# Attention with a third score bank, and turned queries in the output's PSUM bank

### What does this kernel compute?

```python
xn = ln(x, g_norm)
q = (xn @ Wq).reshape(b, n, HEADS, DIM_HEAD).transpose(0, 2, 1, 3)
kv = xn @ Wkv
k, v = (kv[..., :DIM_HEAD], kv[..., DIM_HEAD:])
...
q = l2norm(q) * q_scale
k = l2norm(k) * k_scale
sim = jnp.einsum('bhid,bjd->bhij', q, k) * SCALE
...
sim = sim + attn_bias
sim = jnp.where(causal, neg, sim)
...
attn = jax.nn.softmax(sim, axis=-1)
out = jnp.einsum('bhij,bjd->bhid', attn, v)
out = out.transpose(0, 2, 1, 3).reshape(b, n, HEADS * DIM_HEAD)
return ln(out @ Wout, g_out)
```

### Which lines change?

`ps_qt` is no longer a bank of its own: it is the output's bank `ps_o`, read as float16. The freed bank becomes `ps_s[2]`, and score tile `i` goes to bank `i % 3`. The output product of a pair now waits for VectorE's copy of the turned queries of pair `p + 2` (`qa_ready`), and the turning of queries waits until the output that was last in the bank has been drained (`o_drained`). Of the first tiles of a pair, tile 0 takes the bank of the last pair's tile 6, tile 1 that of tile 7 and tile 2 that of tile 5. A product made once at the start moves from `ps_o` to `ps_pt[0]`.

```diff
--- before.py
+++ after.py
@@ -39,6 +39,7 @@
 HEADSLOTS = 4
 GROUPS = 5
 PSLOTS = 4
+SBANKS = 3
 
 S_AT = [P * t * (t + 1) // 2 for t in range(T)]
 S_N = [P * (t + 1) for t in range(T)]
@@ -288,11 +289,11 @@
         crs = sb("crs", [P, 2, 1])
         res = [sb(f"res{i}", [P, D]) for i in range(2)]
 
-        ps_s = [pb(f"ps_s{i}", [P, N]) for i in range(2)]
+        ps_s = [pb(f"ps_s{i}", [P, N]) for i in range(SBANKS)]
         ps_pt = [pb(f"ps_pt{i}", [P, N]) for i in range(2)]
         ps_o = pb("ps_o", [P, N])
         ps_g = [pb(f"ps_g{i}", [P, N]) for i in range(2)]
-        ps_qt = pb("ps_qt", [P, 2, N], F16)
+        ps_qt = ps_o[:, :].bitcast(F16).rearrange("p (a n) -> p a n", a=2)
 
 
         z = pr[:, :, :].rearrange("p a b -> p (a b)")[:, 0:T * D].rearrange("p (t d) -> p t d", t=T)
@@ -351,6 +352,12 @@
         def slot(p, h):
 
             return (2 * p + h) % HEADSLOTS
+
+        def score_before(i):
+
+            if i >= SBANKS:
+                return i - SBANKS
+            return max(j for j in range(2 * T) if j % SBANKS == i) - 2 * T
 
         def slot_free(n):
 
@@ -527,7 +534,7 @@
                 pe.wait_ge(stage_in[k % 2], 16 * (k // 2 + 1))
                 for a in range(2):
                     q = 2 * j + a
-                    mm = pe.matmul(ps_o[0:H, :], nv_blk[:, q, :], stage[k % 2][:, a * D:(a + 1) * D],
+                    mm = pe.matmul(ps_pt[0][0:H, :], nv_blk[:, q, :], stage[k % 2][:, a * D:(a + 1) * D],
                                    start=q == 0, stop=q == PAIRS - 1)
                 mm.then_inc(nvw_acc, 1)
 
@@ -592,6 +599,7 @@
                 c, h = p // (HC // 2), 2 * (p % (HC // 2))
                 pe.wait_ge(qn_ready, at(b, 2 * T, T * c + T))
                 wait(pe, qa_ready, at(b, PAIRS, p))
+                wait(pe, o_drained, at(b, PAIRS, p - 2))
                 for i in range(2):
                     for t in range(T):
                         mm = pe.transpose(ps_qt[:, i, t * P:(t + 1) * P], qn[c][:, t, h + i, :], ident16[:])
@@ -602,8 +610,8 @@
                 if i == 0:
                     pe.wait_ge(qb_ready, at(b, PAIRS, p + 1))
                     pe.wait_ge(kv_ready, at(b, 1, 1))
-                wait(pe, biased, at(b, 64, 8 * p + i - 1))
-                o = ps_s[i % 2][:, 0:S_N[t]]
+                wait(pe, biased, at(b, 64, 8 * p + score_before(i) + 1))
+                o = ps_s[i % SBANKS][:, 0:S_N[t]]
                 rows = slice(t * P, (t + 1) * P)
                 pe.matmul(o, qa[p % 2][:, h, rows], ka[:, 0:S_N[t]], start=True, stop=False)
                 pe.matmul(o, qb[p % 2][:, h, rows], kb[0:DH + 1, 0:S_N[t]], start=False, stop=True).then_inc(qk_ps, 1)
@@ -624,7 +632,10 @@
                 for m in range(max(0, n - 1), n + 1):
                     pe.wait_ge(pt_drained[m % 2], at(b, 20, m // 2 + 1))
                 if s == 0:
-                    wait(pe, o_drained, at(b, PAIRS, p))
+                    if pair(b, p + 2)[0] is not None:
+                        pe.wait_ge(qa_ready, at(pair(b, p + 2)[0], PAIRS, pair(b, p + 2)[1] + 1))
+                    else:
+                        wait(pe, o_drained, at(b, PAIRS, p))
                     if p == 0:
                         pe.wait_ge(v_ready, at(b, 1, 1))
                 for kb_, places in PV_SETS[s]:
@@ -806,8 +817,8 @@
                     hi_weights(KC + 4)
                     act.wait_ge(nvw_acc, PAIRS // 2)
                     act.wait_ge(zeros, 2)
-                    act.activation(nvw[0:H, :], ps_o[0:H, :], ACT.Copy)
-                    act.activation(nvw[2 * Q:2 * Q + H, :], ps_o[0:H, :], ACT.Copy).then_inc(nvw_hi_made, 1)
+                    act.activation(nvw[0:H, :], ps_pt[0][0:H, :], ACT.Copy)
+                    act.activation(nvw[2 * Q:2 * Q + H, :], ps_pt[0][0:H, :], ACT.Copy).then_inc(nvw_hi_made, 1)
                 for step, (what, i) in enumerate(ORDER):
                     if what == "qk" and fb is not None:
                         h, t = TILE_OF[i]
@@ -1174,7 +1185,7 @@
                     wait(dve, dn_ready, at(b, H, 2 * p - 2))
                 wait_apart(qk_ps, at(b, 64, 8 * p + i + 1))
                 off = (T - 1 - t) * P
-                dve.tensor_tensor_reduce(pr[:, s, S_AT[t]:S_AT[t] + S_N[t]], ps_s[i % 2][:, 0:S_N[t]],
+                dve.tensor_tensor_reduce(pr[:, s, S_AT[t]:S_AT[t] + S_N[t]], ps_s[i % SBANKS][:, 0:S_N[t]],
                                          tb[p % 2][:, h, off:off + S_N[t]], 1.0, nsn[:, t, 2 * p + h:2 * p + h + 1],
                                          ALU.add, ALU.min, mn[:, s, t:t + 1]).then_inc(biased, 1)
 
@@ -1199,7 +1210,7 @@
                 if is_first(b) and p == 0:
                     lo_weights(KC + 4)
                     dve.wait_ge(nvw_hi_made, 1)
-                    dve.tensor_tensor(nvw[Q:Q + H, :], ps_o[0:H, :], nvw[0:H, :].bitcast(F32), ALU.subtract).then_inc(weights, 1)
+                    dve.tensor_tensor(nvw[Q:Q + H, :], ps_pt[0][0:H, :], nvw[0:H, :].bitcast(F32), ALU.subtract).then_inc(weights, 1)
                 for step, (what, i) in enumerate(ORDER):
                     if what == "qk" and fb is not None:
                         add_bias(fb, fp, i)
@@ -1208,7 +1219,7 @@
                         if qp == 0:
                             settle_kv(qb_)
                         dve.wait_ge(qt_ps, at(qb_, PAIRS, qp + 1))
-                        dve.tensor_copy(qa[qp % 2][:], ps_qt[:]).then_inc(qa_ready, 1)
+                        dve.tensor_copy(qa[qp % 2][:], ps_qt).then_inc(qa_ready, 1)
                     if step == QB_AT and pair(b, p + 2)[0] is not None:
 
                         qb_, qp = pair(b, p + 2)
```

### What does the profiler show before the change?

How to read it: one execution, slowest core, us unless ns; L and a number is a source line. 1 busy time by engine, 2 the same in 40 slices (tenths; PEclk the granted TensorE clock), 3 DMA queues, 4 the chain that set the end, 5 groups by cost and what they waited for, 6 DMA issues and landing times.

```text
span 1389.2 us, 22329 instructions
## 1 busy us (share of the span) xinstructions
PE 1026.0 (74%) x5984; PEld 708.6 (51%) x5984; DVE 831.0 (60%) x2182; ACT 603.5 (43%) x1657; POOL 648.7 (47%) x1255
## 2 busy tenths in 40 slices
PE   1480000087989798989888889888988898889887
PEld 1250000045657565656665656565656575657556
DVE  6631000058675867586747775777566856685773
ACT  4230000046563655265525562556255625563670
POOL 4320000046563656265626564656455636563671
PEclk9795555569999999999998999999989999999999
DMA  4139988711112111211121111211121122112111
GB/s 155 40 23 27 29 31 34 67 61 47 31 62 67 56 32 62 79 46 32 62 78 47 32 52 50 85 32 54 50 75 39 31 69 62 56 31 69 54 46 46
DMA packets 39102, 72.89 MB, mean 52 GB/s; under 512 B 4904, under 2 KB 5424, under 8 KB 38960
## 3 DMA queue, kind: packets, MB, share of 16 engines
q1 hardware_dynamic: 38960, 71.20, 26.1%
HBM read 57.56 MB, written 13.63 MB: 51 GB/s over the span
## 4 chain that ended last, share of the span: by engine, by line
PE 38%; issue 15%; DVE 14%; POOL 13%; SPq 11%; ACT 4%; DMA 3%; DVEq 1%; POOLq 0%; ACTq 0%
PE ps_g L655 11%; SPq L436 11%; PE ps_g L546 8%; POOL pr L932 7%; PE ps_o L633 4%; PE ps_pt L618 4%; PE ps_s L608 3%; DVE pr L1177 3%; PE ps_s L609 2%; POOL rq L862 2%; DMA bias_table<-pr 2%; DVE qss L1109 2%; ACT qsq L786 2%; ACT pr L819 1%; PE ps_qt L597 1%
## 5 line engine op out<-in xcount | busy, mean ns | idle before, releaser
L819 ACT ACTIVATE pr<-pr,mn 128x512 f32<-128x512 f32 (+3 forms) x512 | 283.9, 555 | 292.5 <-DVE mn L1177 291.4
L932 POOL TENSOR_TENSOR pr<-pr,rr 128x128 f32<-128x128 f32 (+3 forms) x512 | 364.7, 744 | 0.0
L1177 DVE CUSTOM_DVE_ANT_0 pr<-ps_s,tb,nsn 128x512 f32<-128x512 f32 (+3 forms) x512 | 269.6, 546 | 137.1 <-PE ps_s L609 129.7
L608 PE MATMUL ps_s<-ka,qa 128*128 128x512 f16 (+3 forms) x512 | 164.8, 322 | 115.1 <-DVE mn L1177 88.8
L618 PE MATMUL ps_pt<-ident,pr 128*128 128x128 f32 x1280 | 206.5, 289 | 14.1 <-DVE pts L1222 9.9
L618 PEld LDWEIGHTS ps_pt<-ident,pr 128*128 128x128 f32 x1280 | 159.0, 150 | 33.6 <-issue 19.6
L862 POOL TENSOR_TENSOR rq<-qssg,half 128x8 f32<-128x8 f32 x64 | 106.8, 1669 | 139.0 <-DVE qssg L1112 139.0
L609 PE MATMUL ps_s<-kb,qb 65*128 65x512 f16 (+3 forms) x512 | 164.4, 321 | 0.0
L633 PE MATMUL ps_o<-pts,v 128*64 128x512 f32 (+3 forms) x1024 | 163.8, 452 | 0.0
L608 PEld LDWEIGHTS ps_s<-ka,qa 128*128 128x128 f16 x512 | 51.3, 100 | 207.1 <-DVE mn L1177 133.5
L842 ACT ACTIVATE pts<-ps_pt 128x512 f32<-128x512 f32 x192 | 112.2, 584 | 99.4 <-PE ps_o L633 96.6
(11 more groups left out here) (146 smaller groups left out, 1710.7 us busy)
## 6 DMA issues: line engine op xcount, KB each, us to landing
tb<-bias_table SPq DMA_DIRECT2D x64, 512.0 KB, 3.6
xs<-x SPq DMA_DIRECT2D x32, 256.0 KB, 4.3
res<-x SPq DMA_DIRECT2D x32, 256.0 KB, 3.3
out<-res SPq DMA_DIRECT2D x32, 256.0 KB, 2.0
bias_table<-pr SPq DMA_DIRECT2D x16, 320.0 KB, 37.9
pts<-L_cond_Wq SPq DMA_DIRECT2D x4, 512.0 KB, 5.6
pts<-L_cond_Wout SPq DMA_DIRECT2D x4, 512.0 KB, 4.1
qn<-L_cond_w SPq DMA_DIRECT2D x1, 1024.0 KB, 10.8
```

Source lines behind the costliest of these rows:

```text
L608: pe.matmul(o, qa[p % 2][:, h, rows], ka[:, 0:S_N[t]], start=True, stop=False)
L819: act.activation(e, e, ACT.Exp, bias=mn[:, s, t:t + 1], scale=-1.0, accum_out=rs[:, s, t:t + 1]).then_inc(exp_done, 1)
L932: m = pool.tensor_tensor(e, e, rr[:, s, t:t + 1].broadcast_to([P, S_N[t]]), ALU.mult)
L1177: dve.tensor_tensor_reduce(pr[:, s, S_AT[t]:S_AT[t] + S_N[t]], ps_s[i % 2][:, 0:S_N[t]], tb[p % 2][:, h, off:off + S_N[t]], 1.0, nsn[:, t, ...
```

### How fast was the old version?

| what | before |
|---|---|
| time, median of 3 runs | 1388.64 us (1387.47 to 1389.9) |
| span of the profiled execution | 1389.2 us |
| TensorE matmul busy | 1026.0 us (74%) |
| VectorE busy | 831.0 us (60%) |
| GpSimd busy | 648.7 us (47%) |
| ScalarE busy | 603.5 us (43%) |
| idle of TensorE before the first score matmul (line 608) | 115.1 us, of it 88.8 us for VectorE |
| idle of VectorE before it reads a score tile (line 1177) | 137.1 us, of it 129.7 us for TensorE |

### Did it help?

Run time went up by 2.2%.

The changed kernel takes 1419.29 us (median of four runs, 1416.16 to 1422.3), the kernel before 1388.06 us in the same session: 1.022 times as long, 95% interval 1.0197 to 1.0242, or 31 us more. The profiled executions span 1414.4 us against 1389.2 us, 25.2 us more.

What follows compares the result with a forecast made beforehand. The prediction took TensorE and VectorE to pace each other where the change acts. Its sum, 1388.6 - 22 + 22 + 15, gave about 1403 us, lowered to 1400 us for the clock, with a range of 1372 to 1424 us.

Steps and rivals of the forecast that it cites:

- the new wait: At the output product: it may start only when VectorE has done all eight tiles and copied the turned queries.
- The early score waits go, and half of their 43 us comes back as time: minus 22 us.: TensorE's score-tile waits early in a pair, some 43 us, are removed; half counted as gain, minus 22 us.
- the late score waits: Waits at a pair's last score tile, half of those looked at: removing them brings little, as TensorE reaches the next wait sooner.
- the strongest way to the other side: Removing early score stops moves whole pairs forward: all 43 us return, the clock holds, near 1372 us; faster had chance 0.30.
- A batch's start costs 2.1 us, seven times: plus 15 us.: At a batch's start VectorE settles keys before the copy, delaying the output product: about 2.1 us new, seven times, plus 15 us.
- In other pairs the product starts 0.4 us later, 56 times: plus 22 us.: In 56 pairs the output product waits for the copy of turned queries, 0.4 us each: plus 22 us.
- The clock should fall a little less often.: TensorE's clock, which fell after a 2 us stop, falls less often: about 1403 us becomes 1400 us.

### Why was the prediction right in direction and too small?

The prediction was slower by 11.4 us, to 1400 us; the kernel got slower by 31 us, to 1419.29 us. The direction and the new wait were right, the size was not.

**The main cause.** In the shared bank, the output product can't start before VectorE has copied the turned queries. With the sharing alone and still two score banks, the kernel took 1.0205 times the time before (1.018 to 1.0229), as much as with the whole change (1.022): TensorE waits 42.5 us for that copy, and did not wait for it before. In the changed kernel 22 of the 25 us by which the profiled span grew arise at the starts of the batches: there VectorE settles the keys ahead of the copy, TensorE stands still for 2.75 us, and the product behind the stop runs at half clock. With the settling put behind the copy the ratio fell to 1.0079; the same edit in the kernel before did nothing (0.999). With the copy also ahead of the last score tile in every pair, it was 0.9985 (0.9961 to 1.0009); that last step lowered TensorE's busy time by 20 us, by fewer stretches at half clock, and not the sum of its waits.

**"The early score waits go, and half of their 43 us comes back as time: minus 22 us."** This step failed: the third score bank gave nothing back. With it the kernel stands at 1.022 of the time before, with two score banks and the shared bank at 1.0205. The third bank did take 64 us of score waits away (82.5 to 18.6 us), but TensorE only reached its next waits sooner: for turned groups and split queries it waits 67.0 us instead of 16.4 us, and for the copy at the product 43.4 us, as before 42.5 us. The prediction said of the late score waits that they bring little, since the next wait is only reached sooner; it holds for nearly all of them. Some 10 us of waiting were saved, and the clock took them: behind the same 2.75 us stop at a batch's start all seven products ran at half clock with three score banks, and only two of seven, in part, with two, so that the two pairs there took 216.2 instead of 204.7 us. The prediction had no term for that.

Where the product doesn't wait for the copy, the third bank is worth 1.0%, about 14 us: with the copy reading the unturned queries from SBUF, so that nobody need wait for it, the kernel with three banks took 1387.82 us, and the kernel before with the same copy 1402.09 us. There too the score waits came back at the next waits (69.9 us fewer, 69.3 us more), and most of the gain is a shorter busy time of TensorE, 1023.1 instead of 1033.3 us. So the strongest way to the other side, all 43 us back and 1372 us, isn't reached even then.

**"A batch's start costs 2.1 us, seven times: plus 15 us."** The mechanism was right, the size too small. The rows it was read from give less than it says, 2.77 - 0.93 = 1.84 us, or 13 us in all. The wait came out at 2.75 us, against the 2.77 us read off ahead, and the 0.93 us wait for the second query copy did go. But the product behind the stop ran at half clock, 4.54 us instead of 2.43 us, and the two pairs around it take about 3.2 us more a batch, 22 us in all. With two score banks, where five of the seven products kept the full clock, it is 11 us. Putting the settling behind the copy gave 1.4%, about 20 us, and took the two pairs back to the 193.9 us of the kernel before.

**"In other pairs the product starts 0.4 us later, 56 times: plus 22 us."** The wait is there and its sum is near: where other pairs of the changed kernel have it, it is 0.34 to 1.25 us, and with the settling moved it is 25.1 us in 32 waits. In time, 0.8% or 11 us are left then, half of the term, with the third bank's effect in it. Moving the copy ahead by one tile removed them, though the waits for the copy fell by 5.7 us only, from 25.1 to 19.4 us, and all waits together not at all; TensorE's busy time fell.

**"The clock should fall a little less often."** It didn't. Between 300 and 1350 us the mean granted clock was 0.96 in both kernels. The score waits of up to 2 us, behind one of which the prediction saw it fall, are gone (the longest is 0.9 us), and the stop at the product has taken their place: of the 64 output products, 11 took over 3 us from first to last matmul, before it was 3. The Trainium skill says ("TensorE: Matmul & The Clock Gate", section "What's actually happening") that the half rate is the state at rest, and that activity lifts it. The trace agrees as to the changed kernel, with a granted clock of 0.50 in the product behind the 2.75 us stop; that the same stop left most products at full clock with two score banks shows that its length alone doesn't decide it.

In short, the sum had a gain of 22 us for the third bank that came out at nothing, since its waits came back at the next places and the clock took the rest; a batch start at 15 us that came out at 22, priced without the half clock behind the stop; and other pairs at 22 us that came out at 11. That 1419 us lies inside the stated range is owed to the width of the range and not to the sum.

### What carries over to other kernels?

Before two tiles share a PSUM bank, look at who must have read it before the next writer may start, and at everything that stands ahead of that read in the reader's order. The longest such stretch can set most of the price even if it comes once a batch (20 of 31 us here), and it may be cured by moving a copy up a few places.

Waits that deeper buffering takes away tend to come back at the engine's next waits: of 64 us here, 51 us did. So add up all waits of the engine after the change, not only those that were aimed at, and put its busy time and granted clock beside them, since a kernel with 10 us less waiting can be just as slow.

### What did the runs show of the hardware?

The same stop doesn't always lower the clock. With two score banks and the shared bank, the product behind the same wait ran at full speed in five of seven batches:

```profile
836.24 2.43 PE L644 MATMUL ps_o<-pts,v 128*64 128x512 f32 x16 [2.76 <-DVE qa L1222]
```

With three score banks the same product took 4.53 or 4.54 us behind 2.75 to 2.79 us in all seven. What TensorE did before it in the pair differs: waits of 1.34, 0.18, 0.30 and 0.18 us with two banks, of 0.90, 0.61 and 0.83 us with three. In both kernels the later batches repeat alike, 143.3 us apart, so that one outcome comes back batch after batch. No run tells what decides it, nor, then, whether the 11 us between the two kernels that hang on it are owed to the third bank or to chance.

In part of that stop, VectorE may itself be waiting for GpSimd. The last instruction of the settling writes a single row. In the lead-in, away from the multiplications by which GpSimd normalises, it takes 0.42 us. Ahead of the copy it takes 1.33 us in every batch, and ends 0.28 us after such a multiplication (826.91 + 2.75 = 829.66, against 828.61 + 1.33 = 829.94):

```profile
826.91 2.75 POOL L943 TENSOR_TENSOR pr<-pr,rr 128x128 f32<-128x128 f32 x4
...
828.61 1.33 DVE L1107 TENSOR_SCALAR kb<-mask_u 1x512 f16<-1x512 uint8 x1
```

Behind the copy it starts later against GpSimd and takes 0.72 us, again to about 0.28 us after GpSimd's end:

```profile
826.57 2.75 POOL L943 TENSOR_TENSOR pr<-pr,rr 128x128 f32<-128x128 f32 x4
...
828.87 0.72 DVE L1107 TENSOR_SCALAR kb<-mask_u 1x512 f16<-1x512 uint8 x1
```

So about 0.9 us of the 2.75 us stop (1.33 - 0.42) looks like a wait for GpSimd and not like VectorE's work. No run moved that instruction alone.

Such a wait shows more clearly in VectorE's copy of 128x1024 float16 from SBUF to SBUF. Out of PSUM, in the kernel before, the copy took 0.68 to 0.69 us each time. Out of SBUF it took 0.43 us when GpSimd's normalising had just ended, and up to 1.11 us in the middle of it:

```profile
824.75 1.04 POOL L932 TENSOR_TENSOR pr<-pr,rr 128x512 f32<-128x512 f32 x1
...
826.10 0.43 DVE L1212 COPY qa<-qn 128x1024 f16<-128x1024 f16 x1
```

```profile
1043.65 2.94 POOL L932 TENSOR_TENSOR pr<-pr,rr 128x128 f32<-128x128 f32 x4
...
1044.57 1.11 DVE L1212 COPY qa<-qn 128x1024 f16<-128x1024 f16 x1
```

VectorE was busy for 855.3 us in that kernel, against 831.0 us before. The Trainium skill has a rule for it ("SBUF — State Buffer", section "SBUF: two separate sides"): VectorE in its two-port modes and GpSimd take turns at a shared pair of ports, whole instructions at a time. The trace agrees, with 0.43 against 1.11 us for one and the same instruction; so a source in PSUM can be the steadier one, and in that kernel it was also the faster one (1.0049 with the source in SBUF).
